# Expert weights folded by TensorE into PSUM, the first rows' expert products cut into 13 pieces

**Profiler page.** The page is one execution under the profiler, slowest core; times in us unless marked ns, Lnnn a source line. Parts: engine busy times, 40 slices in busy tenths (PEclk is TensorE's granted clock), DMA queues, the critical chain, the costliest instruction groups (busy, mean ns, idle before and its releaser), DMA issues.

```text
span 324.1 us, 5121 instructions
## 1 busy us (share of the span) xinstructions
PE 275.7 (85%) x1764; PEld 169.3 (52%) x1764; DVE 255.6 (79%) x421; ACT 186.6 (58%) x297; POOL 128.8 (40%) x92
## 2 busy tenths in 40 slices
PE   3903941738998899999999999999999999999994
PEld 1301321305553666664466665566676699856641
DVE  1096878797559998779978879799578997599972
ACT  2757398653786878746487885186394620441151
POOL 2031959580204245582004437030735900654700
PEclk9965895575899999999999999999999975899798
DMA  6920000000000000000000000010010000000002
GB/s 235 418 91 0 0 2 0 2 0 0 2 2 1 1 2 3 0 2 0 0 3 2 0 1 2 2 33 2 0 34 0 2 0 0 3 1 0 2 1 65
DMA packets 3515, 7.41 MB, mean 23 GB/s; under 512 B 281, under 2 KB 2465, under 8 KB 3234
## 3 DMA queue, kind: packets, MB, share of 16 engines
q1 hardware_dynamic: 3490, 7.08, 5.9%
HBM read 6.03 MB, written 1.05 MB: 22 GB/s over the span
## 4 chain that ended last, share of the span: by engine, by line
PE 75%; issue 9%; DVE 9%; ACT 3%; DMA 1%; POOL 1%; DVEq 0%; SPq 0%; ACTq 0%
PE bank L1152 73%; DVE mxt L911 2%; PE bank L1155 2%; DVE w1l L805 2%; DMA cst<-in_consts 1%; DVE yr L976 1%; POOL z L461 1%; DVE tr L1008 1%; POOL z L466 1%; DVE vr L986 0%; ACT l L593 0%; DVE tr L1028 0%; DVE lt L832 0%; ACT osb L732 0%; DVE w L1046 0%
## 5 line engine op out<-in xcount | busy, mean ns | idle before, releaser
L527 POOL TENSOR_TENSOR vr<-vr,cwb 128x1024 f32<-128x1024 f32 x24 | 58.7, 2453 | 14.8 <-DVE vr L986 10.2
L1152 PE MATMUL bank<-tr,w 128*128 128x512 f32 (+1 forms) x104 | 50.0, 616 | 0.0
L911 DVE TENSOR_REDUCE mxt<-bank 128x2 f32<-128x512 f32 x64 | 40.5, 684 | 11.4 <-PE bank L1152 11.4
L1152 PE MATMUL bank<-xh,w1h 128*128 128x512 f32 x104 | 47.2, 454 | 0.8 <-DVE vr L986 0.8
L675 ACT ACTIVATE pt<-bank 128x512 f32<-128x512 f32 x64 | 33.8, 604 | 24.1 <-PE bank L1152 24.1
L726 ACT ACTIVATE tr<-yr,fpar 128x1024 f32<-128x1024 f32 (+1 forms) x28 | 30.0, 1086 | 27.0 <-PE bank L1152 17.0
L976 DVE TENSOR_SCALAR yr<-bank,fpar 128x512 f32<-128x512 f32 x52 | 40.2, 804 | 5.9 <-PE bank L1152 5.7
L521 POOL TENSOR_SCALAR vr<-vr,fpar 128x1024 f32<-128x1024 f32 x12 | 16.0, 1334 | 68.4 <-ACT vr L714 68.4
L1152 PE MATMUL bank<-xh,w1l 128*128 128x512 f32 x104 | 41.6, 400 | 0.0
L1152 PE MATMUL bank<-xl,w1h 128*128 128x512 f32 x104 | 41.4, 398 | 0.0
L1008 DVE SCALAR_TENSOR_TENSOR tr<-tr,yr 128x1024 f32<-128x1024 f32 (+1 forms) x28 | 33.5, 1213 | 2.8 <-ACT tr L726 2.7
(11 more groups left out here) (182 smaller groups left out, 480.8 us busy)
## 6 DMA issues: line engine op xcount, KB each, us to landing
pt<-in_w1a SPq DMA_DIRECT2D x1, 1672.0 KB, 9.3
tr<-in_w1b SPq DMA_DIRECT2D x1, 1672.0 KB, 12.4
xt<-in_x SPq DMA_DIRECT2D x4, 256.0 KB, 9.2
out<-osb SPq DMA_DIRECT2D x8, 128.0 KB, 1.9
w<-in_w SPq DMA_DIRECT2D x1, 832.0 KB, 14.1
cst<-in_consts SPq DMA_DIRECT2D x1, 488.5 KB, 5.0
cst<-in_consts SPq DMA_DIRECT2D x1, 193.5 KB, 4.3
vr<-in_shift SPq DMA_DIRECT2D x1, 6.5 KB
```

The costliest lines, as they stand in the source:

```text
L527: g.tensor_tensor(vr[:, n % NV, :, :], vr[:, n % NV, :, :], cwb[:, u % 2, :].unsqueeze(1).to_broadcast([P, 2, W]), ALU.mult).then_inc(S["v ...
L911: last = v.tensor_reduce(top_of, ps.bank("mx", u, s, c, t)[:, :].rearrange("p (i t) -> p i t", i=2), AX_X, ALU.max)
L1152: return nc.tensor.matmul(out_, lhsT, rhs, start=start, stop=stop, **k)
```

**Timings so far.**

| | before |
|---|---|
| median of the measured executions | 325.62 us (325.33 to 325.69) |
| the profiled execution's own time | 325.96 us |
| its span in the trace | 324.1 us |
| TensorE matmul busy | 275.7 us (85%) |
| VectorE busy | 255.6 us (79%) |
| ScalarE busy | 186.6 us (58%) |
| GpSimd busy | 128.8 us (40%) |
| mean granted TensorE clock over the span | 0.896 |

**Task.**

```python
h = _L0_tok_ref(x, Wf, bf, Wi, bi, Wh, bh)          # 8 x 257 x 128, row 0 of each sequence is the start state
h = h + _L0_attn_ref(_layernorm(h), q_w, kv_w)
h = h + _L0_ffn_ref(_layernorm(h), ...)
...
he = jnp.einsum('nd,edh->enh', xf, expert_w1) + expert_b1[:, None, :]
te = swiglu5(he, ...)       # clip(g), clip(u): g * sigmoid(g * alpha) * gate_scale * (u + up_shift)
oe = jnp.einsum('enh,ehd->end', te, expert_w2) + expert_b2[:, None, :]
y = jnp.einsum('ne,end->nd', cw, oe)
```

**Change tried.**

1. The subtraction of row 0 from the other rows goes from GpSimd to TensorE: for each of 7 parts of 512 columns, one float32 product with the identity copies the weights into a PSUM bank, and a second one with a 2-row selector adds the row terms (minus row 0 on rows 1 to 127, the shift of the up biases on row 0). `w1h` and `w1l` read that bank. The 1672 KB load of the repeated row becomes one of 2 rows, and the load and the addition of the shift (`w1s`) go; `gate_w` is copied from PSUM.
2. The first rows' `zg` holds its high and low inputs side by side (16 columns): one product with `w1h` gives both partial products, one 8 columns wide with `w1l` follows; 52 products take the place of 78. They come in 13 pieces, one a chunk, each with its own place in TensorE's order. VectorE adds the two halves before it clips.
3. Expert products wait for the weight parts that they need, not for all.
4. The tables `AT` (orders of all engines, GpSimd's too) and `BANK_OF` are new throughout. They are left out here, with the constants' packing on the host.

```diff
@@ -48,7 +48,7 @@
 PART_BY = {"t": "VGGG", "d": "VGGG", "hg": "VGGG", "dw": "VVVV", "lf": "VGGG", "h1": "VGGG", "xl": "VVVV", "h2": "GGGG"}
 NY, NV, NT = 3, 3, 4
 NPT = 4
-W1_PARTS = 8
+W1_PARTS = 7
 
 
 def chunks(k):
@@ -79,12 +79,13 @@
     f += [("yo", u), ("out", u), ("store", u)]
     z = []
     if u == UNITS - 1:
-        z += [(n, 0) for n in ("zv", "zc", "zvar", "zrs", "zxn", "zone", "zsplit", "zgate", "zr1", "zexp", "zr2", "zcw", "zg",
-                               "zclip", "zth", "zgg", "zte", "zd", "zy", "zout", "zstore")]
+        z += [(n, 0) for n in ("zv", "zc", "zvar", "zrs", "zxn", "zone", "zsplit", "zgate", "zr1", "zexp", "zr2", "zcw")]
+        z += [("zg", 0, c) for c in range(NC)]
+        z += [(n, 0) for n in ("zclip", "zth", "zgg", "zte", "zd", "zy", "zout", "zstore")]
     return t + a + f + z
 
 
-SETUP_PIECES = [("w1s", 0)] + [(n, 0, k) for k in range(W1_PARTS) for n in ("w1p", "w1h", "w1l")] + [("gw", 0), ("w2s", 0)]
+SETUP_PIECES = [(n, 0, k) for k in range(W1_PARTS) for n in ("wp", "w1h", "w1l")] + [("w2s", 0)]
 PIECES = SETUP_PIECES + [p for u in range(UNITS) for p in unit_pieces(u)]
 
 BY = {
@@ -95,7 +96,7 @@
     "g": "P", "u": "P", "th": "A", "gg": "V", "down": "P", "yo": "V", "out": "PA", "store": "S",
     "zv": "PA", "zc": "PA", "zvar": "P", "zrs": "A", "zxn": "V", "zone": "G", "zsplit": "V", "zgate": "P", "zr1": "V",
     "zexp": "A", "zr2": "V", "zcw": "PA", "zg": "P", "zclip": "V", "zth": "A", "zgg": "V", "zte": "V", "zd": "P", "zy": "V",
-    "zout": "PA", "zstore": "S", "w1s": "V", "w1p": "G", "w1h": "A", "w1l": "V", "gw": "V", "w2s": "V",
+    "zout": "PA", "zstore": "S", "wp": "P", "w1h": "A", "w1l": "V", "w2s": "V",
 }
 
 
@@ -121,50 +122,51 @@
 
 AT = {
     "P": (
-        2, 1, 0, 3, 8, 11, 20, 15, 19, 21, 22, 26, 28, 29, 32, 30, 34, 23, 27, 31, 33, 39, 40, 35, 42, 45, 48, 52,
-        62, 54, 55, 63, 57, 96, 60, 59, 64, 70, 99, 56, 72, 58, 75, 101, 68, 76, 65, 83, 102, 74, 81, 80, 84, 104,
...
@@ -172,15 +174,15 @@
 }
 
 BANK_OF = (
-    0, 1, 2, 3, 4, 5, 6, 7, 1, 0, 2, 3, 6, 7, 4, 3, 1, 3, 5, 2, 6, 7, 2, 6, 0, 5, 1, 7, 2, 6, 0, 5, 4, 1, 7, 6, 0,
-    2, 5, 4, 0, 7, 2, 6, 5, 4, 0, 3, 7, 1, 2, 6, 4, 0, 3, 7, 1, 2, 6, 4, 0, 3, 6, 5, 4, 7, 1, 2, 6, 5, 4, 7, 1, 0,
-    3, 2, 6, 5, 4, 7, 1, 0, 6, 5, 1, 4, 7, 0, 3, 6, 1, 4, 7, 0, 3, 5, 1, 7, 4, 0, 3, 6, 5, 7, 2, 4, 0, 5, 7, 2, 4,
-    0, 5, 3, 7, 1, 2, 4, 5, 0, 3, 7, 1, 2, 4, 0, 7, 5, 1, 2, 4, 0, 5, 3, 2, 6, 1, 7, 0, 5, 3, 2, 6, 1, 4, 5, 7, 0,
-    3, 2, 0, 6, 1, 4, 3, 2, 0, 6, 1, 4, 3, 2, 7, 0, 6, 5, 3, 6, 2, 7, 0, 6, 5, 2, 7, 6, 0, 4, 2, 7, 6, 5, 0, 4, 2,
-    7, 0, 3, 4, 5, 7, 0, 1, 2, 4, 5, 6, 2, 4, 1, 7, 5, 0, 2, 4, 1, 0, 1, 2, 4, 6, 7, 5, 0, 1, 2, 4, 7, 6, 5, 0, 1,
-    2, 4, 7, 1, 2, 4, 0, 5, 7, 1, 6, 4, 5, 7, 4, 1, 7, 6, 0, 1, 7, 4, 6, 0, 5, 1, 7, 4, 6, 0, 4, 7, 6, 0, 1, 5, 4,
-    7, 6, 1, 5, 4, 7, 3, 6, 7, 0, 4, 6, 5, 2, 1, 5, 3, 0, 1, 3, 0, 1, 2, 3, 5, 6, 4, 1, 2, 3, 7, 6, 4, 5, 2, 1, 3,
-    4, 5, 7, 3, 1, 5, 4, 6, 6, 3, 1, 0, 3, 1, 0, 7, 3, 6, 1, 0,
+    0, 1, 2, 3, 4, 5, 6, 7, 0, 1, 2, 6, 3, 7, 5, 2, 1, 0, 6, 2, 4, 3, 5, 7, 0, 6, 2, 7, 4, 2, 0, 6, 5, 3, 4, 2, 0,
+    6, 5, 3, 7, 4, 2, 0, 6, 5, 3, 7, 4, 6, 2, 0, 3, 7, 4, 2, 1, 6, 3, 5, 7, 4, 2, 1, 6, 3, 5, 7, 4, 0, 2, 3, 7, 1,
+    6, 0, 2, 3, 7, 1, 5, 4, 6, 0, 2, 3, 7, 1, 5, 0, 3, 2, 7, 1, 0, 4, 5, 6, 2, 7, 1, 0, 4, 5, 7, 1, 0, 4, 5, 1, 2,
+    0, 4, 5, 7, 2, 1, 0, 4, 7, 2, 1, 0, 4, 2, 5, 0, 5, 7, 2, 3, 4, 2, 7, 1, 0, 2, 5, 7, 1, 0, 2, 5, 3, 7, 0, 2, 5,
+    6, 6, 1, 3, 7, 0, 2, 5, 1, 3, 7, 2, 0, 6, 1, 3, 4, 0, 7, 6, 1, 4, 3, 7, 0, 6, 4, 1, 5, 3, 2, 0, 5, 6, 4, 3, 1,
+    7, 5, 6, 4, 3, 7, 1, 5, 0, 4, 3, 7, 1, 5, 0, 4, 6, 1, 0, 5, 3, 6, 1, 0, 5, 7, 6, 0, 2, 5, 6, 0, 4, 3, 1, 2, 5,
+    6, 0, 7, 3, 1, 2, 5, 6, 0, 7, 3, 2, 5, 3, 6, 0, 7, 1, 4, 6, 3, 2, 7, 0, 1, 5, 4, 2, 6, 1, 4, 3, 2, 7, 4, 1, 5,
+    3, 6, 7, 0, 1, 5, 3, 7, 6, 2, 4, 5, 3, 7, 6, 2, 4, 5, 1, 3, 6, 1, 7, 5, 6, 0, 7, 5, 3, 7, 5, 0, 4, 6, 2, 5, 7,
+    1, 0, 2, 4, 2, 0, 4, 5, 6, 1, 7, 0, 2, 1, 7, 4, 5, 6, 1, 0, 4, 5, 6, 1, 5, 0, 7,
 )
 
 
@@ -239,7 +243,7 @@
         instruction.then_inc(self.free[self.place[key][0]], 1)
 
 
-def build(nc, x_in, consts_in, w1a_in, w1b_in, shift_in, w2_in, out):
+def build(nc, x_in, consts_in, w1a_in, w1b_in, w2_in, out):
     ctx = ExitStack()
     with ctx:
         def sb(name, shape, dt=F32):
@@ -311,9 +314,9 @@
         zsum = sb("zsum", [P, 2])
         zcwr = sb("zcwr", [P, 8, E])
         zo = sb("zo", [P, P])
-        shift = vr[0:1, :, :, :].rearrange("p a b c -> p (a b c)")[:, 0:NC * P].rearrange("p (c n) -> p c n", n=P)
+        zsp = z3[:, 0, 0:2 * NC * B].rearrange("p (k c b) -> p k c b", k=2, b=B)
         w1_raw = pt[:, :, :, :].rearrange("p a b c -> p (a b c)")[:, 0:W1COLS + E]
-        w1_row = tr[:, :, :, :].rearrange("p a b c -> p (a b c)")[:, 0:W1COLS + E]
+        w1_row = tr[0:2, :, :, :].rearrange("p a b c -> p (a b c)")[:, 0:W1COLS + E]
 
         memory = [ctx.enter_context(nc.psum_tensor(f"bank{i}", [P, 512], F32)) for i in range(BANKS)]
         full = [sem(f"psum_full{i}") for i in range(BANKS)]
@@ -401,8 +404,7 @@
             return tile[:, n, 0:len(chunks(k)), :].rearrange("p c n -> p (c n)")
 
         def w1_part(k):
-            step = W1COLS // W1_PARTS
-            return slice(k * step, (k + 1) * step)
+            return slice(k * W, min((k + 1) * W, W1COLS))
 
         x_units = x_in.rearrange("p (u n) -> u p n", u=UNITS)
         out_units = out.rearrange("(s u) n c -> u s n c", s=2)
@@ -415,7 +417,6 @@
             sp.dma_start(cst[:, NFIRST:], consts_in[:, NFIRST:]).then_inc(s_const, 16)
             sp.dma_start(xt[:, 1, :], x_units[1]).then_inc(s_x[1], 16)
             sp.dma_start(w1_raw, w1a_in).then_inc(s_w1a, 16)
-            sp.dma_start(shift, shift_in.rearrange("p (c n) -> p c n", n=P)).then_inc(s_shift, 16)
             sp.dma_start(w1_row, w1b_in).then_inc(s_w1b, 16)
             sp.dma_start(xt[:, 2, :], x_units[2]).then_inc(s_x[2], 16)
             sp.dma_start(w2[:, :, :], w2_in.rearrange("p (c n) -> p c n", n=P)).then_inc(s_w2, 16)
@@ -450,11 +451,6 @@
             g.memset(ztwo[:, :], NONE).then_inc(s_zero, 1)
             g.memset(zl[:, :], NONE).then_inc(s_zero, 1)
             g.memset(zt[:, :, :], 0.0).then_inc(s_zero, 1)
-
-            def w1p(u, k):
-                pool.wait_ge(s_w1s, 1)
-                pool.wait_ge(s_w1b, 16)
-                g.tensor_tensor(w1_raw[:, w1_part(k)], w1_raw[:, w1_part(k)], w1_row[:, w1_part(k)], ALU.subtract).then_inc(s_w1p, 1)
 
             def t_(u):
                 ge(pool, "l3", u + 1)
@@ -565,8 +561,9 @@
                     name=nc.get_next_instruction_name(), act_func_set_id=number, ins=[], outs=[]))
 
             def w1h_(u, k):
-                act.wait_ge(s_w1p, k + 1)
-                a(w1h[:, w1_part(k)], w1_raw[:, w1_part(k)], ACT.Copy).then_inc(s_w1h, 1)
+                ps.filled(act, "wp", 0, k)
+                n = w1_part(k).stop - w1_part(k).start
+                a(w1h[:, w1_part(k)], ps.bank("wp", 0, k)[:, 0:n], ACT.Copy).then_inc(s_w1h, 1)
 
             def z_(u, j):
                 ps.filled(act, "z", u, j)
@@ -669,8 +666,8 @@
                 n = 4 * u + 2 * s + c
                 ps.filled(act, "st", u, s, c, t)
                 if u == 0 and s == 0:
-                    act.wait_ge(s_w1l, W1_PARTS)
-                    act.wait_ge(s_gw, 1)
+                    for k in range(W1_PARTS):
+                        ps.filled(act, "wp", 0, k)
                 ge(act, "pv", n - NPT + 1)
                 last = a(pt[:, n % NPT, 2 * t:2 * t + 2, :].rearrange("p i t -> p (i t)"), ps.bank("st", u, s, c, t)[:, :],
                          ACT.Exp, scale=SCORE_SCALE)
@@ -719,7 +716,8 @@
                 n = NP * u + k
                 act.wait_ge(s_par, PARS)
                 if u == 0:
-                    act.wait_ge(s_gw, 1)
+                    for j in range(W1_PARTS):
+                        ps.filled(act, "wp", 0, j)
                 clipped(act, "g", GATE_BY, n, "gcv", "gcg")
                 down_done(act, n - NT)
                 r = col(2 * k)
@@ -794,21 +792,13 @@
         def _(dve):
             v = nc.vector
 
-            def w1s(u):
-                dve.wait_ge(s_w1a, 16)
-                dve.wait_ge(s_shift, 16)
-                up_rows = w1_raw[0:1, 0:W1COLS].rearrange("p (c k n) -> p c k n", k=2, n=P)[:, :, 1, :]
-                v.tensor_tensor(up_rows, up_rows, shift, ALU.add).then_inc(s_w1s, 1)
-
             def w1l_(u, k):
                 dve.wait_ge(s_w1h, k + 1)
-                v.tensor_tensor(w1l[:, w1_part(k)], w1_raw[:, w1_part(k)], w1h[:, w1_part(k)].bitcast(F32), ALU.subtract)\
-                    .then_inc(s_w1l, 1)
-
-            def gw(u):
-                dve.wait_ge(s_w1a, 16)
-                dve.wait_ge(s_w1b, 16)
-                v.tensor_tensor(gate_w[:, :], w1_raw[:, W1COLS:W1COLS + E], w1_row[:, W1COLS:W1COLS + E], ALU.subtract).then_inc(s_gw, 1)
+                n = w1_part(k).stop - w1_part(k).start
```

(100 more changed lines are left out.)

**Effect.** The edit saved 6.6% of the run time.

| | before | after |
|---|---|---|
| median | 325.48 us (325.26 to 325.69) | 303.48 us (303.01 to 305.43) |
| ratio | | 0.9336, 95% interval 0.9293 to 0.9378 |
| profiled execution, span | 325.96 us, 324.1 us | 303.86 us, 302.0 us |
| TensorE matmul busy | 275.7 us (85%) | 275.3 us (91%) |
| VectorE busy | 255.6 us | 239.7 us |

Each kernel's time in this document is the median of its measured executions; one that took over 1.5% longer than the shortest of its kernel is left out of it and named beside it.

A forecast was written before the change was run, and what follows sets the result against it. TensorE was taken to wait mostly up to about 72 us and never to lack work from 80 us on; 4 us from the front plus 7 from the first rows' products gave about 11 us less, 315 us, range 307 to 321.

The forecast's parts named there:

- The front brings 4 us: Up to about 72 us, where TensorE mostly waits: deleting the folding and relieving VectorE brings 4 us earlier arrival at dense work.
- about 8 us of low parts: VectorE, 16 to 32 us: 12.9 us of low parts become seven 512-wide ones, about 5 us, so 8 less.
- only part of this lies on the chain of unit 0: Up to about 72 us: of the work taken off GpSimd and VectorE, only 4 us counted as earlier arrival at dense work.
- the 1643 ns of a low part beside GpSimd: VectorE, 16 to 32 us: low parts cost 1643 ns each beside GpSimd's folding; 691 ns was assumed for a 512-wide PSUM subtraction.
- The price of the new products: TensorE before about 72 us: 14 float32 products at 755 ns, about 10.6 us, go into time that it has free.
- The first rows' products, "6 to 7 us": From 80 us on: 52 eight-column-type products in 13 pieces between wide products, 5.8 us for 14.2; 6 to 7 us let through.
- the 8.4 us: TensorE's first rows' products: 52 at 0.11 us take 5.8 us where 78 held it 14.2 us, 8.4 less.
- busy 15.86 of 16 us right behind: VectorE, said to be this busy right behind the eight-column products, so only 6 to 7 us of 8.4 were let through.
- The way to the other side: New products ahead of unit 0's chain, small pieces lowering the clock: nothing gained, ends near 330 us; slower had 0.04.

**Why the prediction had the way right and the size wrong.**

The prediction was 315 us, 11 us less than before: 4 us from the front, 6 to 7 us from the first rows' products. The kernel took 303.48 us, 22.0 us less. The direction was right, the time lies below the range of 307 to 321 us, and the step that failed is the front.

**The main cause.** TensorE stopped waiting ahead of the experts' products: up to the first product with the experts' weights it was idle for 42.7 us before and 18.1 us after. That product starts at 94.8 us and not at 109.7 us, which is 14.8 of the 22.1 us between the two spans; the other 7.3 us lie behind it, in the main at the first rows' products. Four kernels show what opened the front (us from the start of the span; the first rows' products lie behind both places, so the third row stands for the new orders alone):

| | unit 0's score products start | first product with the experts' weights | between |
|---|---|---|---|
| before | 55.17 | 109.67 | 54.5 |
| fold alone moved to TensorE, old orders (318.68 us) | 55.14 | 102.54 | 47.4 |
| everything changed, but the fold left on GpSimd (311.10 us) | 55.50 | 101.76 | 46.3 |
| full change (303.48 us) | 48.56 | 94.84 | 46.3 |

Ahead of the score products neither the fold nor the new orders gain anything alone, and together they gain 6.6 us. Behind the score products either one alone gains nearly all: 7.1 us the fold, 8.2 us the orders, and 8.2 us both. That the two single gains of the third column, 7.1 and 7.9 us, add up to about the 14.8 us of both is chance; they are not two separate savings. Each row is one profile. A second profile of each of the last two programs up to these places (its only difference lies behind them) has 56.01 and 101.65 us, and 47.94 and 93.31 us, so the 6.6 us stand clear of what single profiles differ by, and 7.1 against 8.2 us does not.

**"The front brings 4 us" (wrong: 14.8 us).** The prediction saw that VectorE would be relieved of about 8 us of low parts and 1.9 us of an addition, and that TensorE was idle there, and then let through 4 us because "only part of this lies on the chain of unit 0". Two things were wrong in that step.
- The low parts were taken for work that lies beside the chain for the most part. The chain of waits of the kernel before has them as 8.2% of its stretch up to 70 us: three of them, 5.8 us, stood in VectorE's list between unit 0's row maxima (its reductions of the score products) and held the next products up. They were on the path in full, and are gone from there with the fold alone and with the new orders alone. The rest of the 7.1 or 8.2 us was not tried apart; the mean granted clock from 64 to 80 us was 0.61 before and 0.86 with the fold alone.
- The new orders were counted as nothing. In the kernel before TensorE waited 10.7 us, up to 55.17 us, for a PSUM bank that VectorE frees with a step of unit 2, which needs ScalarE's and then GpSimd's steps of unit 2. GpSimd starts on these at 48.3 us before, at 47.8 us with the fold alone, at 49.0 us with the new orders and the fold on GpSimd, and at 41.6 us with both. So the 2.1 us that the fold alone gave ahead of unit 0's first centring product (27.15 us against 29.26) were lost in that wait, and with the new orders alone the same product came only at 32.27 us. Which entries of the lists and banks matter for this was not tried.

**What GpSimd's work cost VectorE (seen, not priced).** The prediction put the 1643 ns of a low part beside GpSimd down as a saving on that row only. But other VectorE steps beside GpSimd had been slow as well. With subtractions of 128x512 put on an otherwise idle GpSimd, read by nobody, the full change took 307.43 us instead of 303.48: VectorE's subtraction of 128x512 in unit 0's scan went from 0.69 to 1.75 us, and the first centring product from 27.22 to 30.51 us. So about half of the 7.6 us that the fold costs on GpSimd in the new orders is slower VectorE work, and the rest (waits for GpSimd's results, the 1.9 us addition, the wide load, low parts read from SBUF) wasn't split further. The Trainium skill states, in "SBUF — State Buffer", section "Who interferes with whom", that a VectorE instruction with two SBUF inputs contends with a GpSimd instruction that reads SBUF, and one with a single SBUF input outside the 2-port modes does not. This case agrees on both sides: a low part of 128x416 that reads both inputs from SBUF took 1.99 us beside GpSimd's steps for unit 1 in the kernel before (3.98 us for two at 31.66 us), and one of 128x512 that reads a PSUM bank and SBUF took 0.65 us beside them in the kernel after (1.29 us for two at 29.52 us). So the fold in PSUM also took the low parts out of that contention, beside GpSimd work that stayed.

**The price of the new products (wrong, and harmless).** The prediction took 14 float32 products at 755 ns, 10.6 us. They cost 14.4 us, 13.1 for the six wide parts and 1.3 for the short one. A row of the float32 products has two records for one product (x24 for 12 products of the first stage), so 755 ns was the mean length of one record; the same row's 15.1 us are 1.26 us for each of the 12 products, partly at the lower clock. At the upper clock level the first stage's products start 0.86 us apart, those of the fold 1.05 us. It cost nothing: TensorE was idle there, and had all four first parts done at 22.7 us, 4.5 us before unit 0's next product could start. The Trainium skill says in "FP8 and Floating Point Precision", section "TensorE Precision Notes", that true float32 takes four passes; an estimate from that, 4 x 512 columns at 2.4 GHz, is 0.85 us, beside the 0.86 us measured. The prediction did say that these products fall into free time, and that held.

**The first rows' products, "6 to 7 us" (close, for reasons that were partly wrong).** They hold TensorE 6.9 us and not 14.2, where the prediction had 5.8. With only the old form put back into the full change the kernel took 310.57 us, 7.1 us more. The pieces were said to stand between wide products, but 11 of 13 stand in one block, and the clock falls there too. There are 52 products and not 78, and most of them are through, 0.11 us apart, before the clock falls; how much the fewer products and how much the 13 pieces bring was not tried apart. Between 1.4 and 2.4 us were taken off the 8.4 us for VectorE, "busy 15.86 of 16 us right behind". Those 16 us begin 9.8 us behind the block; right behind it VectorE was busy for 6.26 of 9.8 us. In the changed kernel TensorE is never idle from 230 to 284 us, while VectorE is busy for 11.12 of 14.2 us from 260 us on. So the size came out right with a block that took longer than expected and a deduction that was not needed, and that is luck in part.

**The way to the other side (330 us: new products ahead of unit 0, clock falling around the small pieces).** Its first half was real in one run: with the fold alone in banks that came free late, unit 0's centring product started at 34.55 us and the kernel took 321.59 us; the same pieces in other banks gave 318.68 us. The changed kernel's lists avoid it.

**What to carry to other kernels.**

When work leaves an engine off the critical path, price its neighbours too: what else stood in the lists between the products that the bottleneck waits for, and which VectorE steps were slow because GpSimd read SBUF beside them. When a change comes with new orders and banks, look in the kernel before for waits that the change itself doesn't lift (here 10.7 us for a PSUM bank), and measure each half alone and both together, at marks inside the kernel: here the totals of the halves looked like a sum, and the marks showed that one part needed both and another part either one. Work moved into a bottleneck's idle time is free only if its own waits, for a bank or a load, can't reach the next product of the chain.

**What the runs showed of the hardware that was not expected.**

- The granted clock fell to 1.2 GHz in stretches in which TensorE had no idle time at all, only narrow products: in the kernel before in the block of 78 (mean 0.63 over 14.2 us), in the changed one near the end of the block of 11 pieces (mean 0.85 over that block, 0.54 over the 5.4 us behind it). With the old form in the new orders it stayed low to nearly 8 us behind the block. In that profile it took 9.8 us more from the first expert product to the end (217.0 against 207.2), which is more than the 7.3 us between the two forms' own time (14.2 and 6.9 us); by the medians it is 7.1 us.
- The same program up to the same place had a different clock in two executions: 0.57 and 0.79 from 48 to 64 us, and the first expert product came at 94.8 and at 93.3 us. Differences of a microsecond or two between single profiles are within that.
- Behind the first expert product the times often repeat to 0.1 us: 207.2 us in three profiles whose fronts differ by 7 us, and 214.4 us in two. They don't always: the kernel with the fold in badly placed banks, whose program is the same there as before, took 212.8 us, at a mean clock of 0.97 and not 0.95, and the new orders with the old form of the first rows' products took 217.0 and 218.6 us.
